# Score stages: the shifts of a unit turned by one product and sent into the stack by eight transfers

**Trace summary.** How to read it: one execution, slowest core, us unless ns; L and a number is a source line. 1 busy time by engine, 2 the same in 40 slices (tenths; PEclk the granted TensorE clock), 3 DMA queues, 4 the chain that set the end, 5 groups by cost and what they waited for, 6 DMA issues and landing times. The chain is left out here.

```text
span 3088.5 us, 52577 instructions
## 1 busy us (share of the span) xinstructions
PE 2786.4 (90%) x19478; PEld 1587.9 (51%) x19478; DVE 2411.3 (78%) x3684; ACT 2183.8 (71%) x3837; POOL 284.1 (9%) x462
## 2 busy tenths in 40 slices
PE   6869999869999999968999989999998776799999
PEld 4644444423333333353444456778886444578887
DVE  6678999499999999757999554587776777777776
ACT  2357888659999999964888823288886544378887
POOL 1030000110000000030000020100000333300000
PEclk9968999879999999986999989899999888799999
DMA  1043220040100001033221030021111555211111
GB/s 30 0 130 69 43 36 10 6 113 22 22 22 19 17 21 22 2 104 74 43 43 22 2 84 1 1 49 47 47 46 39 150 156 162 78 45 54 54 49 48
DMA packets 96489, 153.02 MB, mean 50 GB/s; under 512 B 16080, under 2 KB 40688, under 8 KB 96240
## 3 DMA queue, kind: packets, MB, share of 16 engines
q1 hardware_dynamic: 96240, 149.74, 19.0%
HBM read 119.29 MB, written 29.62 MB: 48 GB/s over the span
## 5 line engine op out<-in xcount | busy, mean ns | idle before, releaser
L842 DVE TENSOR_REDUCE nested_a_halves<-banks 128x2 f32<-128x1024 f32 x512 | 613.2, 1222 | 75.4 <-PE banks L934 72.3
L889 ACT ACTIVATE nested_a_p<-banks 128x512 f32<-128x512 f32 x1024 | 552.9, 598 | 116.0 <-PE banks L964 93.6
L842 DVE TENSOR_REDUCE wide_a_halves<-banks 128x2 f32<-128x1024 f32 x512 | 593.9, 1218 | 33.5 <-PE banks L934 32.4
L889 ACT ACTIVATE wide_a_p<-banks 128x512 f32<-128x512 f32 x1024 | 553.9, 598 | 45.0 <-PE banks L964 33.6
L1789 DVE TENSOR_TENSOR mix_e_h_low<-mix_e_h,mix_e_h_high 128x512 fp32r<-128x512 f32 x512 | 351.0, 690 | 175.8 <-ACT mix_e_h_high L1918 168.5
L1933 ACT ACTIVATE mix_e_h<-banks,mix_b_folded 128x512 f32<-128x512 f32 x512 | 353.3, 690 | 109.6 <-PE banks L1995 109.3
L977 PE MATMUL banks<-nested_a_p,nested_values 128*32 128x256 f32 x4096 | 329.3, 400 | 0.0
L977 PE MATMUL banks<-wide_a_p,wide_values 128*32 128x256 f32 x4096 | 321.3, 391 | 0.0
L1918 ACT ACTIVATE mix_e_h_high<-mix_e_h 128x512 fp32r<-128x512 f32 x512 | 319.7, 625 | 0.0
L934 PE MATMUL banks<-nested_k_stack,nested_q_stack 48*128 48x512 f32 x1024 | 274.1, 530 | 40.8 <-DMA nested_q_stack<-nested_q_parts 21.3
L964 PE MATMUL banks<-nested_q_stack,nested_k_stack 50*128 50x512 f32 x1024 | 253.1, 424 | 11.3 <-ACT nested_a_p L889 10.2
(11 more groups left out here) (350 smaller groups left out, 3942.2 us busy)
## 6 DMA issues: line engine op xcount, KB each, us to landing
mix_e_gate<-mix_gates_t SPq DMA_DIRECT2D x128, 256.0 KB, 3.1
rec_k_p<-rec_k_rows SPq DMA_DIRECT2D x64, 256.0 KB
rec_v_p<-rec_v_rows SPq DMA_DIRECT2D x128, 128.0 KB
nested_q_stack<-nested_q_parts SPq DMA_DIRECT2D x96, 128.0 KB
nested_q_parts<-nested_q_cut SPq DMA_DIRECT2D x16, 512.0 KB
nested_k_parts<-nested_k_cut SPq DMA_DIRECT2D x16, 512.0 KB
nested_k_stack<-nested_k_parts SPq DMA_DIRECT2D x32, 256.0 KB
mix_raw_w<-L_ffn_w_t SPq DMA_DIRECT2D x16, 512.0 KB, 8.9
```

Of the source, the lines that this page charges most:

```text
L842: dve.tensor_reduce(halves[:, half, i, 2 * a:2 * a + 2], bank[:, at:at + 2, :], AX, ALU.max).then_inc(maxed, 1)
L889: act.activation(p[:, kt % 4, j, :], bank[:, ST + n % RING, :], ACT.Exp, scale=scale).then_inc(probs, 1)
```

**Timings so far.**

| what | value |
|---|---|
| time, median of 3 | 3088.03 us |
| the profiled execution: time, span | 3090.26 us, 3088.5 us |
| busy share: PE, DVE, ACT, POOL | 90%, 78%, 71%, 9% |
| nested score stages, row maxima (L842) | 512 of 1222 ns |
| nested score stages, exponentials (L889) | 1024 of 598 ns |
| wide score stage, row maxima (L842) | 512 of 1218 ns |
| wide score stage, exponentials (L889) | 1024 of 598 ns |

**Computes.**

```python
x = x + causal_attention(layernorm(x))
x = x + nested(layernorm(x))     # 8 heads, width 16
x = x + wide(layernorm(x))       # 16 heads, width 8
x = x + nested(layernorm(x))
x = x + linear_attention(layernorm(x)); x = x + experts(x)
x = x + recurrent(layernorm(x));        x = x + experts(x)

# inside nested and wide, for each batch and head:
attn = softmax(einsum('bhqd,bhkd->bhqk', q, k) * scale)     # 1024 x 1024
out  = einsum('bhqk,bhkd->bhqd', attn, v)
```

**Patch.** The four products that turned a quarter of the queries each, with 8 columns of shifts as weights, become one product with 32 columns as weights. Its result has 32 partitions of 128 queries, so ScalarE copies 32x128 where it copied 8x512. GpSimd writes the shifts in the order of part, head, slab and quarter. Each row of the stack takes two slabs of 512 queries. A transfer used to fill both slabs of a row from two partitions of 512; now it fills one slab from four partitions of 128, and there are eight transfers for a unit in place of four.

```diff
-    SHIFT_LOADS = 2 * hd.per_tile * 16
+    SHIFT_LOADS = 2 * G * 16
...
-        shift = sb("shift", [P, 4, 2, G], BF16)
-        shift_rows = sb("shift_rows", [8, 2, T2], hd.kind)
+        shift = sb("shift", [P, 2, G, 4], BF16)
+        shift_rows = sb("shift_rows", [8 * G, 2, P], hd.kind)
+        by_row = lambda ap: ap.rearrange("p i (s h) -> p h s i", h=hd.per_tile)
+        part_of = lambda c: shift[:, c].rearrange("p (h s) i -> p h s i", h=hd.per_tile)
...
                             row = h * hd.span + hd.rows + part
-                            heads = slice(part * G + h, part * G + G, hd.per_tile)
-                            sp.dma_start(hd.plain(q_stack[row:row + 1, slot(u), :, qc * T2:(qc + 1) * T2]),
-                                         hd.plain(shift_rows[heads, qc, :])).then_inc(shift_in, 16)
+                            for slab in range(hd.slabs):
+                                at = ((part * hd.per_tile + h) * hd.slabs + slab) * 4
+                                sp.dma_start(hd.plain(q_stack[row:row + 1, slot(u), slab, qc * T2:(qc + 1) * T2]),
+                                             hd.plain(shift_rows[at:at + 4, qc, :])).then_inc(shift_in, 16)
...
-                    pool.tensor_copy(shift[:, :, 0, :], top[:, u % 2]).then_inc(high_made, 1)
+                    pool.tensor_copy(part_of(0), by_row(top[:, u % 2])).then_inc(high_made, 1)
                     pool.wait_ge(high_made, u + 1)
-                    pool.tensor_tensor(shift[:, :, 1, :], top[:, u % 2], shift[:, :, 0, :], ALU.subtract).then_inc(shifts_made, 1)
+                    pool.tensor_tensor(part_of(1), by_row(top[:, u % 2]), part_of(0), ALU.subtract).then_inc(shifts_made, 1)
...
-                    act.activation(shift_rows[:, u % 2, :], bank[0:8, special_place(u - 1) + 1, :],
+                    act.activation(shift_rows[:, u % 2, :], bank[0:8 * G, special_place(u - 1) + 1, 0:P],
                                    ACT.Copy).then_inc(shift_copied, 1)
...
-                    for i in range(4):
-                        last = pe.matmul(bank[0:8, special_place(u - 1) + 1, i * P:(i + 1) * P],
-                                         shift[:, i].rearrange("p c j -> p (c j)"),
-                                         core.ident_bf[:], start=True, stop=True)
-                    last.then_inc(shift_turned, 1)
+                    pe.matmul(bank[0:8 * G, special_place(u - 1) + 1, 0:P], shift[:].rearrange("p c j i -> p (c j i)"),
+                              core.ident_bf[:], start=True, stop=True).then_inc(shift_turned, 1)
```

**Effect.** Run time went up by 0.85%.

The changed kernel takes 3113.18 us (median of 5 runs, 3104.99 to 3119.9) against 3087.56 us for the kernel before in the same comparison. The ratio is 1.0085, with a 95% interval of 1.0061 to 1.0109: slower by 0.85%, or 25.6 us. The profiled execution has a span of 3112.4 us (3088.5 before).

The account below looks back on a forecast made before the run. It took TensorE's wait for each unit's last shift transfer as binding: 2.4 us of issues less 0.7 us of head gives 1.7 us, 1.2 us after absorption, over 64 units 77 us, hence 3165 us, range 3075 to 3190.

Parts of the forecast that it names:

- Slower: Score stages: eight issues lengthen each unit's path to its first shifted score, net 1.7 us; chance of slower 0.72.
- four more issues: Tail of each unit's transfers: eight issues instead of four, at 559 ns each plus gaps, add about 2.4 us.
- the shorter head: Turn and copy: three of four products go (about 0.3 us), the copy loses about 0.4 us; 0.7 us saved.
- the chain: Shifts, turn, copy, issues, then first shifted score in each unit: expected to end 2.4 - 0.7 = 1.7 us later.
- An issue as cheap as a stack load: Transfer issues: at 0.30 us each, eight match four, the 0.5 us wait vanishes, near 3050 us; chance of faster 0.19.
- The wait for the transfers already binds: Before each unit's first shifted score: TensorE already waits for the last transfer, by about 0.5 us.
- the part absorbed: TensorE's other waits, for VectorE and ScalarE, shrink meanwhile, so 1.2 us of 1.7 us per unit remains.

**Why the prediction was right in its direction and wrong in its size.**

The main cause of the 25.6 us is the doubling of the transfers for a unit. With the new product and copy kept and four transfers put back, the kernel took 3085.93 us, a ratio of 0.9987 (0.9962 to 1.0013) to the kernel before. The eight issues let the last shifts arrive after TensorE needs them, and this costs in two places: some 0.24 us in each wide unit, and some 9 to 11 us in a last nested unit whose clock falls.

**Slower, because four more issues cost more than the shorter head gives back: right.** An issue of the new shape takes 573 ns and eight take 4.91 us; four took 2.39 us. The head, from the start of the turn to the end of the copy, went from 1.01 us to about 0.53 us (978.97 to 979.50), so 0.5 us was saved where 0.7 us was reckoned. From the turn to the last data the chain grew by about 2.0 us (1.7 us reckoned): from 972.34 to 976.4 before, from 978.97 to 985.1 after. An issue as cheap as a stack load (0.30 us), the way in which the time would have ended on the other side, did not come about. That the sign came out right was partly luck: as the next step shows, the growth of 2.0 us passed a slack of 1.8 us that was not in the reckoning.

**The wait for the transfers already binds, by about 0.5 us in every unit: wrong, and this is the step that failed.** The gap of 0.5 us before the first shifted score of a unit was real, but the transfers didn't make it. Their last data moved at about 976.4 us and the score started at 978.68, over 2 us later; after the change 0.3 to 0.5 us is enough between the two. The row of that score named ScalarE's exponential as what ended its wait. With the shorter product and copy kept and four transfers put back, the last data came 2.5 us ahead of the score, and the gap was the same: the two scores of the pair started at 973.43 and 973.96 us. The code gives a reason, which no run tested: 32 scores go round three PSUM banks, so the first score of a unit takes the bank of exponential 30 of the unit before, and waits for it, where three places back would be exponential 29. So the transfers had about 1.8 us of slack, and of the 2.0 us only some 0.24 us came through: the wide unit went from 20.21 to 20.42 us and a little more, and the typical nested unit stayed at 21.8 us. The term that was mis-sized is the part absorbed: 0.5 of 1.7 us were reckoned, and about 1.8 of 2.0 us were measured. I had reckoned 1.2 us for each of 64 units, 77 us; the wide stage lost 8.7 us in the trace.

The Trainium skill, Perfetto Trace Analysis, section "DMA Instruction — HWDGE (DVE, Sync)", says that the row of an issue ends when the sequencer is free, and that the movement of the data isn't in it. The trace agrees: the four issues of the wide unit ended at 975.77 us, and data still moved at 976.3 to 976.45 us.

**TensorE's clock: left out.** Around the last unit of a nested layer no scores of a next unit fill TensorE's program. There it now stood idle for 1.01 us waiting for the shifts, and the granted clock fell 1.1 us after the score that had waited. From first score to last exponential that unit took 29.1 us at a mean clock of 0.58, against 20.1 us at 1.00 before, so TensorE was mostly at 1.2 GHz instead of 2.4. The wait alone does not decide it: the other nested layer's last unit waited 0.96 us in the same trace and kept its clock. In the three traces with the new product and copy and eight transfers in all nested units it struck one of the two nested layers each time, the second one twice and the first one once (with four in the wide stage); in the trace of the kernel before with eight transfers it struck both. With eight transfers in these two units alone the kernel took 3096.6 us, ratio 1.0025 (1.0006 to 1.0044), and both units were slow (28.8 and 30.7 us). With four there and in the wide stage, and eight in all other nested units, it took 3089.97 us, ratio 1.0004, and both took 20.0 us.

The Trainium skill, TensorE: Matmul & The Clock Gate, section "HAM oscillation — how this bites in real kernels", describes a kernel whose waits for transfers bring the clock down, so that the work behind the wait runs slow too. Its waits take about 3 to 5 us. The trace agrees that slow work can follow such a wait, and differs in its length: here it was 1.01 us, with a mean clock of 0.58 behind it.

**The sum.** 8.7 us in the wide stage and about 10 us in one nested unit make up most of the 23.9 us between the two traces. Of the rest, 3.5 us lie ahead of the score stages, where the code is the same. With four transfers in the wide stage alone the kernel took 3103.35 us, 17 us more than with four everywhere, and with eight in the two last nested units alone only 5.7 us more than the kernel before; what the nested stages lose beyond these two units is not settled. The 3165 us predicted were too high by 52 us, because slack was read as a wait. Where a wait came through, its price was partly not its own length but the clock behind it.

**Shorter product and copy: worth nothing that the time shows.** With four transfers the wide unit takes 20.21 us, as before, although the copy falls from 586 to 267 ns. The head of a chain that has slack isn't on the path. With eight transfers, where the slack is used up, the kernel with the old product and copy took 3203.06 us, some 90 us more than the changed one; its transfers had another shape too, so the head's part of that is not known.

**What to carry to other kernels.**

A gap in front of an instruction doesn't say which of its waits made it: read the releaser in its row, and compare the time at which the data moved with the time at which it was used, before a transfer is called binding. What a longer chain costs is its growth less its slack. Then look at where the consumer has nothing else to do, at the ends of stages, since an idle microsecond of TensorE there was followed, in seven of ten such units here, by 9 to 11 us lost to the clock.

**What the runs showed of the hardware that was not expected.**

- A wait of 1.01 us was followed by a unit mostly at the lower clock: 9.0 us more in 29.1 us. Rows that are busy do not show a high clock: TensorE's rows fill all of the 23.7 us from 1769.3 to 1793.0 us, at a clock of 0.50, and with eight transfers in the last nested units alone one of these was busy for 30.17 of 30.70 us at 0.51. In the second trace of the changed kernel the clock was back at full 4.6 us before the unit ended.
- It doesn't strike each time. Of the ten last nested units with eight transfers, in five traces, seven fell; they had waited 0.97 to 1.42 us for the shifts. The three that kept their clock had waited 0.96, 0.96 and 1.00 us. Of the six in three traces with four transfers there (the kernel before, four everywhere, and four in the last units) none waited for the shifts and none fell.
- An issue of these small transfers hardly depends on its shape: by the median 559 ns for two runs of 512 elements in bf16, 573 ns for four of 128, 611 ns for eight of 128 into two rows, and 589 ns for one run of 512 (there up to 1666 ns). In these kernels the number of issues counts for more than their shape.
- The kernel before with its four products and its copy, but eight transfers of one partition of 512, took 3203.06 us, ratio 1.0369 (1.0325 to 1.0412). Its chain is only some 0.8 us longer than that of the changed kernel (on the mean 7.35 against 6.57 us from the turn to the score in the wide stage). Between these two kernels the cost grew much faster than the chain. One wide unit took 24.74 us at a mean clock of 0.86; in it TensorE waited 1.85 us for the shifts, the clock fell within that wait, and the stack loads moved after it. What the clock and what the loads added is not separated, and the trace is of an execution 37 us longer than its kernel's median.
